# First layer's routing in pieces over two attention steps, and more places for the outputs of an expert layer's single blocks

**Trace summary.** How to read it: one execution, slowest core, us unless ns; L and a number is a source line. 1 busy time by engine, 2 the same in 40 slices (tenths; PEclk the granted TensorE clock), 3 DMA queues, 4 the chain that set the end, 5 groups by cost and what they waited for, 6 DMA issues and landing times.

```text
span 1054.1 us, 21432 instructions
## 1 busy us (share of the span) xinstructions
PE 965.7 (92%) x6330; PEld 695.2 (66%) x6330; DVE 691.8 (66%) x2589; ACT 631.3 (60%) x1945; POOL 650.7 (62%) x803
## 2 busy tenths in 40 slices
PE   5788799999998978999999999999898899999965
PEld 2565466666668976666665665556666788999955
DVE  6977777886773324867778677677885574445634
ACT  4348767767765546677776775766665564444432
POOL 4663588788756543676686668788746651555540
PEclk9789999999999999999999999999999999999997
DMA  9400202302337764033031230321222035787758
GB/s 292 78 7 1 47 27 62 73 26 60 84 104 181 216 204 117 6 75 65 16 70 25 46 70 26 70 56 50 55 66 68 31 102 136 227 231 226 214 168 240
DMA packets 95444, 103.20 MB, mean 98 GB/s; under 512 B 10095, under 2 KB 83030, under 8 KB 95088
## 3 DMA queue, kind: packets, MB, share of 16 engines
q1 hardware_dynamic: 88752, 89.36, 33.4%
q0 software_dynamic: 6592, 12.65, 3.5%
HBM read 77.54 MB, written 23.50 MB: 96 GB/s over the span
## 4 chain that ended last, share of the span: by engine, by line
PE 54%; DVE 18%; ACT 8%; POOL 7%; issue 6%; DMA 5%; SPq 1%; POOLq 0%; DVEq 0%; ACTq 0%
PE bank L1285 10%; PE bank L772 7%; PE bank L1314 7%; PE bank L783 7%; PE bank L1341 5%; DVE arena L1973 5%; ACT arena L1697 4%; PE bank L1329 4%; PE bank L1304 4%; PE bank L1364 3%; DMA expert_out<-RA 2%; DVE arena L1982 2%; DMA expert_out<-arena 2%; POOL arena L1071 2%; DVE arena L1873 2%
## 5 line engine op out<-in xcount | busy, mean ns | idle before, releaser
L1697 ACT ACTIVATE arena<-arena 128x128 f32<-128x128 f32 (+1 forms) x512 | 226.9, 446 | 102.1 <-DVE arena L1973 101.8
L1973 DVE CUSTOM_DVE_ANT_0 arena<-bank,arena 128x128 f32<-128x128 f32 (+1 forms) x512 | 183.1, 413 | 115.2 <-PE bank L1314 112.3
L1285 PE MATMUL bank<-arena 128*128 128x512 f32 x384 | 211.4, 637 | 7.7 <-ACT arena L1686 5.2
L1071 POOL TENSOR_TENSOR arena<-arena 128x512 f32<-128x512 f32 x128 | 133.3, 1045 | 127.8 <-ACT arena L1673 108.7
L1982 DVE COPY arena<-bank 128x384 f32<-128x384 f32 x256 | 130.1, 549 | 21.3 <-PE bank L1329 21.0
L1086 POOL TENSOR_TENSOR arena<-arena 128x512 f32<-128x512 f32 x128 | 129.8, 1050 | 1.3
L1673 ACT ACTIVATE arena<-bank 128x512 f32<-128x512 f32 x192 | 112.7, 587 | 27.7 <-PE bank L1285 27.4
L1329 PEld LDWEIGHTS bank<-const,arena 128*128 128x128 f32 x768 | 91.4, 142 | 55.6 <-issue 55.2
L738 POOL DMA_INDIRECT expert_out<-arena x71 | 71.3, 1005 | 90.8 <-DVE arena L868 40.5
L1314 PE MATMUL bank<-arena 64*128 64x128 f32 (+1 forms) x1024 | 118.5, 350 | 6.6 <-DVE arena L1973 6.0
L1341 PE MATMUL bank<-arena 128*64 128x256 f32 (+1 forms) x1024 | 112.2, 340 | 6.6 <-DVE arena L1982 6.2
(11 more groups left out here) (302 smaller groups left out, 1641.3 us busy)
## 6 DMA issues: line engine op xcount, KB each, us to landing
arena<-in_wp SPq DMA_DIRECT2D x40, 514.0 KB
arena<-recip_rows SPq DMA_DIRECT2D x30, 512.0 KB, 6.4
XN<-in_wp SPq DMA_DIRECT2D x24, 514.0 KB
arena<-expert_rows SPq DMA_DIRECT2D x46, 129.0 KB
arena<-in_b SPq DMA_DIRECT2D x64, 64.0 KB
arena<-expert_out SPq DMA_DIRECT2D x16, 256.0 KB, 5.2
expert_out<-fill SPq DMA_DIRECT2D x11, 338.6 KB
expert_rows<-fill SPq DMA_DIRECT2D x1, 2644.5 KB, 21.7
```

Of the source, the lines that this page charges most:

```text
L1071: pool.tensor_tensor(sq[:, i % 2], r, r, ALU.mult).then_inc(S["sq_done"], 1)
L1285: mm = pe.matmul(RING[bnk][:, :], xa[:, p, t * P:(t + 1) * P], wqkv[:, 512 * k:512 * k + 512], start=True, stop=True)
L1697: ins = act.activation(w, w, ACT.Exp, bias=nm[:, p, 16 * t + h:16 * t + h + 1], scale=-1.0, accum_out=den[:, p, 16 * t + h:16 * t + h + 1])
L1973: ins = v.tensor_tensor_reduce(out=SPb[:, c % 2, 384 * k + P * t:384 * k + P * t + n], in0=SBANK[k][:, P * t:P * t + n], in1=alibi[:, h, N ...
```

**Starting point.**

| what | value |
|---|---|
| time, median of 3 runs | 1060.05 us (1060.01 to 1069.24) |
| profiled execution, its own time | 1055.93 us |
| its span in the profile | 1054.1 us |
| TensorE matmul busy | 965.7 us, 92% |
| VectorE, ScalarE, GpSimd busy | 691.8, 631.3, 650.7 us |
| mean granted TensorE clock | 0.981 |
| HBM read, written | 77.54 MB, 23.50 MB |
| VectorE's waits for sends, second layer's experts (L859) | 41.2 us in 33 waits |
| the same, first layer's experts | 32.0 us in 19 waits |

**Task.**

```python
def reference(x, ...):
    xn = layernorm(x)
    s = L0_attention(xn)            # 16 heads of 64, 2 null keys, ALiBi, causal, l2-normalised q and k
    logits = xn @ gate_W + gate_b; top1 = argmax(logits)
    g = silu(sum over e of mask_e * (gelu(xn @ W1[e] + b1[e]) @ W2[e] + b2[e]))
    x = x + s * g
    xn = layernorm(x)
    s = L1_attention(xn)            # one head, causal, residual and layer norm inside
    gates = softmax(xn @ Wg); idx1, idx2 = the two best experts; w1, w2 = their shares
    # rows go to xe[e, position], position = count of earlier rows of that expert
    ye = gelu(xe @ W1[e] + b1[e]) @ W2[e] + b2[e]
    g = silu(ye[idx1, pos1] * w1 + ye[idx2, pos2] * w2)
    return x + s * g
```

**Change tried.** The routing of the first layer gets memory of its own behind the block tables, so that it shares none with the attention's second output buffer. It is cut into pieces of one to three instructions that stand behind `turned` in the parts of step 0 (`masks` in parts 0 to 2, ranks on TensorE in part 3, `totals` in 4, `counts` in 5 and 6, the first of `rows` in 7) and of step 1 (`rows`, `blocks`, `rows` in parts 0 to 4). ScalarE's wait for the slots in step 1 goes. GpSimd's eight scatters of step 1 come two at a time from its fifth square on.

Outputs and row numbers of single blocks get other places. In the first layer three more places are added and the nine single blocks are spread over seven; block 22 waits until blocks 15, 16 and 17 are sent. In the second layer each single block has its own place, so that none waits for a send, and its rows are loaded into a buffer of their own (`SROWS`) during the blocks of 256 rows.

```diff
@@ -38,6 +38,14 @@
 SMALL = tuple(tuple(range(n, n + NSMALL)) for n in NBIG)
 SMALL_OF_FOUR = ((), ())
 PERIOD = ((4, 11), (4, 27))
+
+
+NOWN = (3, NSMALL)
+PLACES = (tuple(j % 4 if j < 15 else (4, 5, 6, 3, 0, 1, 2, 4, 5)[j - 15] for j in range(NBIG[0] + NSMALL)),
+          tuple(j % 4 if j < NBIG[1] else 4 + j - NBIG[1] for j in range(NBIG[1] + NSMALL)))
+NPLACES = 4 + 1
+
+AGAIN = (22, None)
 assert all((u - NSMALL) % 2 == 0 for u in UNITS_OF) and (NBLK0, NBLK1) == (24, 40)
 NOROWS0 = UNITS_OF[0] * BLK
 
...
@@ -254,6 +262,9 @@
         at[0] = FC1 + NT * D
         DG = take(len(BYPE) * 4 * 2 * D).rearrange("p (q t k n) -> p q t k n", t=4, k=2, n=D)
         warm = take(1)
+
+        SROWS = take(NSMALL * ROW).rearrange("p (k d) -> p k d", k=NSMALL)
+        YROWS1 = take(NOWN[1] * ROW).rearrange("p (k d) -> p k d", d=ROW)
         LAST = (0, 1, 3, 2, 4, 6, 5, 7)
 
         def ffn_buffers(wb, b2b, xb, hT, xbT, yb, idx):
...
@@ -285,6 +296,7 @@
         rowtab0 = spare[0:1, SIZES[1] + SIZES[2]:SIZES[1] + SIZES[2] + NBLK0].bitcast(I32)
         rowtab = (rowtab0, rowtab1)
         TAB = (TAB0, [FX, UX, CGX, HALF, UNI, FIRST, STEPS, CMP, RSJ])
+        OWN = (RA[:, SIZES[5] + SIZES[6] + 4 * D:SIZES[5] + SIZES[6] + 4 * D + NOWN[0] * ROW].rearrange("p (k d) -> p k d", d=ROW), YROWS1)
         th = RA[:, SIZES[5] + SIZES[6]:SIZES[5] + SIZES[6] + 4 * D].rearrange("p (i n) -> p i n", i=2)
 
         LG0 = OT1[:, :, :].rearrange("p c n -> p (c n)")
...
@@ -420,48 +432,52 @@
         et = lambda x: x.rearrange("p (e t) -> p e t", e=E)
         cc = lambda lo, n: const[:, lo:lo + n]
 
-        def masks(v, link, mem, M1):
-
-            LG, EQ, TOT, INC, MX, KM, PZ, CNT, CMP = mem
+        def masks(v, link, parts):
+
             w8 = cc(C_W8, E).unsqueeze(1).to_broadcast([P, NT, E])
             up = lambda x: x.unsqueeze(2).to_broadcast([P, NT, E])
-            link(v.tensor_reduce(MX, te(LG), AX.X, ALU.max))
-            link(v.tensor_tensor(te(EQ), te(LG), up(MX), ALU.is_equal))
-            link(v.tensor_tensor(te(EQ), te(EQ), w8, ALU.mult))
-            link(v.tensor_reduce(KM, te(EQ), AX.X, ALU.max))
-            v.tensor_tensor(te(M1), te(EQ), up(KM), ALU.is_equal).then_inc(S["mask_ready"], 1)
-
-        def totals(v, mem, keep, before, total):
-
-            TOT = mem[2]
+            if 0 in parts:
+                link(v.tensor_reduce(MX0, te(LOG0), AX.X, ALU.max))
+            if 1 in parts:
+                link(v.tensor_tensor(te(EQ0), te(LOG0), up(MX0), ALU.is_equal))
+                link(v.tensor_tensor(te(EQ0), te(EQ0), w8, ALU.mult))
+            if 2 in parts:
+                link(v.tensor_reduce(KM0, te(EQ0), AX.X, ALU.max))
+                v.tensor_tensor(te(M1_0), te(EQ0), up(KM0), ALU.is_equal).then_inc(S["mask_ready"], 1)
...
+
             v.wait_ge(S["rank_full"], 1)
-            v.tensor_copy(keep, before[:, 0:256])
-            v.tensor_copy(et(TOT), te(total[:, 0:256]).rearrange("p t e -> p e t")).then_inc(S["rank_evac"], 1)
+            v.tensor_copy(RANK0, before[:, 0:256])
+            v.tensor_copy(et(TOT0), te(total[:, 0:256]).rearrange("p t e -> p e t")).then_inc(S["rank_evac"], 1)
             v.wait_ge(S["rank_evac"], 1)
 
-        def counts(v, link, mem):
-
-            LG, EQ, TOT, INC, MX, KM, PZ, CNT, CMP = mem
-            link(v.tensor_tensor_scan(INC, cc(C_RS, 256), TOT, 0.0, ALU.mult, ALU.add))
-            link(v.tensor_copy(CNT[:, 0:8], et(INC)[:, :, NT - 1]))
-            link(v.tensor_tensor(INC, INC, TOT, ALU.subtract))
-
-        def blocks(v, link, layer, held, nthr):
+        def counts(v, link, part):
+
+            if part == 0:
+                link(v.tensor_tensor_scan(INC0, cc(C_RS, 256), TOT0, 0.0, ALU.mult, ALU.add))
+            if part == 1:
+                link(v.tensor_copy(CNT0[:, 0:8], et(INC0)[:, :, NT - 1]))
+                link(v.tensor_tensor(INC0, INC0, TOT0, ALU.subtract))
+
+        def blocks(v, link, layer, held, nthr, parts=(0, 1)):
 
...
@@ -510,19 +526,20 @@
                 v.tensor_scalar(rowtab[layer][:, 0:n], RSJ[0:1, 0:n], float((NOROWS0, NOROWS)[layer]), None, ALU.min)\
                  .then_inc(S["tables_ready"], 1)
 
-        def rows(v, link, mem, M1, before, part):
-
-            LG, EQ, TOT, INC, MX, KM, PZ, CNT, CMP = mem
+        def rows(v, link, part):
+
             if part == 0:
-                link(v.tensor_tensor(te(LG), te(before), et(INC).rearrange("p e t -> p t e"), ALU.add))
-                link(v.tensor_tensor(EQ, LG, M1, ALU.mult))
-                link(v.tensor_reduce(PZ, te(EQ), AX.X, ALU.add))
+                link(v.tensor_tensor(te(ROWS0), te(RANK0), et(INC0).rearrange("p e t -> p t e"), ALU.add))
             if part == 1:
-                link(v.tensor_scalar(CNT[:, 24:32], TAB[0][1][:, 0:E], float(BLK), None, ALU.mult))
-                link(v.tensor_tensor(te(EQ), te(M1), CNT[:, 24:32].unsqueeze(1).to_broadcast([P, NT, E]), ALU.mult))
-                link(v.tensor_reduce(KM, te(EQ), AX.X, ALU.add))
-                link(v.tensor_tensor(KM, KM, PZ, ALU.add))
-                v.tensor_copy(slots[:, 0, :], KM).then_inc(S["slots_ready"], 1)
+                link(v.tensor_tensor(ROWS0, ROWS0, M1_0, ALU.mult))
+                link(v.tensor_reduce(PZ0, te(ROWS0), AX.X, ALU.add))
+            if part == 2:
+                link(v.tensor_scalar(CNT0[:, 24:32], TAB[0][1][:, 0:E], float(BLK), None, ALU.mult))
+                link(v.tensor_tensor(te(ROWS0), te(M1_0), CNT0[:, 24:32].unsqueeze(1).to_broadcast([P, NT, E]), ALU.mult))
+            if part == 3:
+                link(v.tensor_reduce(KM0, te(ROWS0), AX.X, ALU.add))
+                link(v.tensor_tensor(KM0, KM0, PZ0, ALU.add))
+                v.tensor_copy(slots[:, 0, :], KM0).then_inc(S["slots_ready"], 1)
 
 
...
@@ -664,13 +681,33 @@
                 return i * len(few) + (NBIG[layer] - len(few) + k)
             return i * (NBUF - len(few)) + (len(few) + q - k)
 
+        def place(layer, j, q):
+            return PLACES[layer][j] if isinstance(j, int) else q
+
+        def outputs(layer, j, q):
+            k = place(layer, j, q)
+            n = 1 if single(layer, j, q) else 2
+            return OWN[layer][:, k - NBUF, 0:D] if k >= NBUF else FFNB[layer][5][:, k, 0:n * D]
+
+        def numbers(layer, j, q):
+            k = place(layer, j, q)
+            n = 1 if single(layer, j, q) else 2
+            return OWN[layer][:, k - NBUF, D:D + 1].bitcast(I32) if k >= NBUF else FFNB[layer][6][:, k, 0:n]
+
+        def sent_by(layer, k, last):
+
+            return sum(16 if m in SMALL[layer] else 32 for m in range(last) if min(PLACES[layer][m], NBUF) == k)
+
+        def sender(layer, j, q):
+            return f"sent{min(place(layer, j, q), NBUF)}"
+
         def sends(layer, j, q, i):
 
-            before = layer * sum(16 if m in SMALL[0] else 32 for m in range(q, NBLK0, NBUF))
+            k = place(layer, j, q)
+            before = layer * sent_by(0, k, NBLK0)
             if isinstance(j, int):
-                return before + sum(16 if m in SMALL[layer] else 32 for m in range(q, j, NBUF))
-            n = 16 if q in SMALL_OF_FOUR[layer] else 32
-            return i * n + (before + 32 - n)
+                return before + sent_by(layer, k, j)
+            return i * 32 + before
...
@@ -682,6 +719,13 @@
                 src = xe[layer][bass.ds(row, n * BLK), :].rearrange("(t p) d -> p t d", p=P)
                 sp.dma_start(xb[:, q, 0:n], src).then_inc(S[f"rows_in{q}"], 16)
 
+            def load_single(k):
+
+                at_ = k + NBIG[1]
+                row = sp.value_load(rowtab[1][0:1, bass.ds(at_, 1)], min_val=0, max_val=NOROWS)
+                dst = SROWS[:, k] if isinstance(k, int) else SROWS[:, bass.ds(k, 1)].rearrange("p k d -> p (k d)")
+                sp.dma_start(dst, xe[1][bass.ds(row, BLK), :]).then_inc(S["single_rows"], 16)
+
             def load_weights(j, q, i):
...
@@ -692,7 +736,11 @@
 
                 sp.wait_ge(S["ye_evac"], j + (base + 1))
                 load_weights(j + NBUF, q, i + 1)
-                if more:
+                if layer and q == 1 and not isinstance(j, int):
+                    load_single(i)
+                if layer and isinstance(j, int) and last <= j < last + NSMALL - last // NBUF:
+                    load_single(j - last + last // NBUF)
+                if more and not (layer and single(1, j + NBUF + 2 if isinstance(j, int) else j, q)):
                     sp.wait_ge(S["xT_evac"], j + (base + 3))
                     load_rows(j + NBUF + 2, (q + 2) % NBUF, i + (q + 2 + NBUF) // NBUF)
 
...
@@ -729,15 +777,14 @@
                 step(j, j % NBUF, j // NBUF, j + NBUF + 2 < nblk)
 
         def ffn_send(pool, layer, nblk, base):
-            yb, idx = FFNB[layer][5:7]
-
             def send(j, q, i):
                 pool.wait_ge(S["ye_evac" if layer else "y_ready"], j + (base + 1))
                 pool.sem_inc(S["send_seen"], 1)
```

(113 more changed lines are left out.)

5 lines of the change are left out of this document (3 added, 2 removed).

**Effect.** Change in run time: -1.5%.

The changed kernel takes 1044.5 us (median of 4 runs, 1043.0 to 1050.97) against 1060.03 us for the kernel before (median of 4), a ratio of 0.9847 with a 95% interval of 0.981 to 0.9884; the two medians alone give 0.9853. Predicted were 1044 us. In every ratio of this document, executions more than 1.5% above the quickest of their kernel are left out, which are two in all (1063.7 and 1064.0 us, of the kernel with the routing alone). The profiled execution took 1045.1 us with a span of 1043.3 us. The span before was 1054.1 us, so the two profiles differ by 10.8 us and the medians by 15.5: the profiled execution of before, at 1055.93 us, is a quick one of its kind.

A forecast was written before the change was run, and what follows sets the result against it. The prediction took TensorE to bound the kernel in most places. Routing 6 us, first tail 6 and second tail 4 made 16 us, so 1060 - 16 = 1044 us, range 1037 to 1053.

The forecast's parts named there:

- TensorE is the bound in most places, and the change acts in steps 0 and 1 and in the two tails, where it isn't: Whole kernel: TensorE busy 20.00 of 20 us in steady attention; idle time to win in steps 0 and 1 and both tails.
- Routing gives back about 6 us of 8.3: Steps 0 and 1, 88 to 128 us: TensorE 8.3 us short of full; routing in VectorE's slack returns about 6 us.
- Some is lost to scatters, which start later: Steps 0 and 1: the rest of the 8.3 us goes to start-up work and later scatters; no separate size given.
- The first tail gives 6 us, the second 4: Tails of both layers' experts: of 9.2 and 6.9 us idle, 6 and 4 us come back once sends hold no buffers.
- 2.5 to 2.7 us that were forecast for after: Both tails: pace of each block with sends seven deep or never waited for, about 2.5 to 2.7 us.
- Weight loads close up: Both tails: named with pipeline filling and draining as why only 6 and 4 us are taken; no size of its own.
- A single block needs 1.16 + 1.36 us of TensorE: Tails: a block's TensorE work, 1.16 + 1.36 us, against 4.17 us for a send to land, so buffers come free late.
- Scatters hold the squares back by as much as the routing gives, and loads stretch each single block to the old pace, near 1062 us: Strongest counter-case: paired scatters delay GpSimd's squares in steps 1 and 2, closer weight loads slow tails; ends near 1062 us.

**Why the prediction came out right, and which of its terms did not.**

The gain has two causes, each of which was run alone. With the first layer's routing in pieces, VectorE no longer holds up the scores of the first attention step (step 0), which became 9.3 us shorter, while the next one became 5.0 us longer; the routing alone gave a ratio of 0.9916 (0.9885 to 0.9948), 5.5 to 12.2 us of 1059. With more places for their outputs, the single blocks at the end of each expert layer (the tails) no longer hold TensorE up behind their sends (8.4 and 6.4 us of its waits before), and the tails became 4.0 and 1.8 us shorter; the places alone gave 0.9938 (0.9913 to 0.9964), 3.8 to 9.2 us. The product, 0.9854, is close to the 0.9847 of the whole change.

- **"TensorE is the bound in most places, and the change acts in steps 0 and 1 and in the two tails, where it isn't": right.** Steps 2 to 5, which the change leaves alone, took 157.5 us before and 157.3 after.
- **"Routing gives back about 6 us of 8.3": near enough in the total, but what happens inside is larger both ways.** Step 0 became 9.3 us shorter (56.8 to 47.5 us from the first scores), since VectorE no longer stands in front of the scores with blocks of 2 to 4 us. The 8.3 us of idle time were read between 88 and 128 us, which leaves out the masks: they had cost TensorE a wait of 3.1 us before 88 us. Step 1 became 5.0 us longer (40.3 to 45.3). The net in the traces is 4.3 us to the end of step 1; the ratio of the routing alone says 5.5 to 12.2 us, its median 5.1.
- **"Some is lost to scatters, which start later": right in direction, and the largest loss that the traces show.** The slots are ready at 131.7 us in place of 116.7, and GpSimd then sends two scatters behind each of four squares: a square every 3.5 us. With one scatter for each square instead, one came every 2.26 us and step 1 took 39.8 us. Of the 5.5 us between the two, some 3.9 us are two waits of TensorE for VectorE, and the rest goes with the clock, which was 0.96 on the mean over the 45.3 us of step 1 and 1.00 over the 39.8. VectorE's pieces, still in place there, cost nothing visible.
- **"The first tail gives 6 us, the second 4": the step that failed.** The traces show 4.0 and 1.8 us, and the runs with the places alone 3.8 to 9.2 us for both. The terms were taken from TensorE's idle time in the tails (9.2 and 6.9 us) as if the sends were nearly all that stood in the way. The pace of the second tail, 2.69 us a block before, was already inside the 2.5 to 2.7 us that were forecast for after; it came out at 2.68. Its gain lies at the entry to the tail: from block 28 to block 31, the first single one, 10.0 us became 8.3. In the first tail 3.00 us a block went to 2.77, and some of that is clock: before, TensorE worked from 389 to 394 us at a mean clock of 0.66, behind a wait of 3.86 us, which costs at most 1.7 us (an estimate: 5 us times 0.34), and after the change it ran at 1.00 throughout.
- **"Weight loads close up": right, and it should have been a term of its own.** With the sends out of the way TensorE waits for the loads of weights and second bias, 4.5 to 5.9 us from issue to landing with only four buffers. With only half of each single block's weights loaded that became 2.9 to 3.4 us and a block 2.52 and 2.20 us; without the bias load as well, 2.09 and 1.96 us (one execution each).
- **"A single block needs 1.16 + 1.36 us of TensorE": too much.** With the loads cut down a block took 1.96 us in all. The eight instructions of the second product, read as 1.36 us from 389.33 us on, took 0.89 us elsewhere: the granted clock was 0.80 in the microsecond from 389 us and 0.50, that is 1.2 GHz, in the next. The row was one of a slow stretch and not the price of a block.
- **The sum.** The terms as traced, 4.3 + 4.0 + 1.8 us, with 1.4 us by which the first scores came earlier and less 0.7 us net elsewhere (1.3 us were lost among the blocks of 256 rows), make the 10.8 us between the two profiled spans; the medians differ by 15.5. The 1.4 us are no work of the change: from 30 us to the first scores the mean granted clock was 0.79 before and 0.89 after, and across all traces the first scores come at 61.2 to 61.6 us with 0.89, at 62.4 to 62.9 with 0.84 and at 63.0 to 64.3 with 0.79 or 0.80. The profiled execution of before (1055.93 us) is at the low end of that kernel's runs (1055.4 to 1065.2 in 21), and in which stages its slower executions spend the other 3 to 4 us no trace here shows. They have the lower clock: the seven quickest of the 21 have a mean of 0.982, the seven slowest 0.976, and lie 6.7 us apart. The four executions of the changed kernel show 0.980 to 0.991, the slowest of them (1050.97 us) the 0.980. So some of the 15.5 us goes with the clock, which no term of the forecast had. A tail forecast that was too large and a base that was higher than the traced execution made up for each other, and 1044 us hit partly by that luck.
- **"Scatters hold the squares back by as much as the routing gives, and loads stretch each single block to the old pace, near 1062 us": both effects came, and both were smaller than the gains.** The scatters cost step 1 its 5.0 us against 9.3 us won in step 0, and the second tail kept its old pace (2.69 and 2.68 us a block) but was entered 1.7 us sooner.

The Trainium skill, "DMA: Bandwidth & Descriptors", section "Anatomy of one DMA — SWDGE (gpsimd) path", gives a transfer issued through GpSimd a fixed part of about 2.0 us, most of it the confirmation that the last byte has landed, and a part that grows with the bytes. The loads here are issued by SyncE, so only the shape is compared, and it fits: with half the weight bytes the time to landing fell from 4.5 to 5.9 us to 2.9 to 3.4 us, and did not go below 2.9. The size does not follow from one transfer alone, as weights, bias, rows and sends were in flight together (the DMA engines were busy 0.76 of the time between 985 and 1010 us with full loads, 0.44 with half).

**What to carry to other kernels.**

Before a wait is removed, read the pace of the stage beside its idle time: where blocks already run at the pace expected of the next limit, only the entry to the stage can be gained. List what else has the same few buffers (here weights and bias, four deep) and take its time to landing as the next bound. When work is spread out on one engine, look at which engine gets its results later and all at once: two scatters behind each square cost 5 us of step 1, one behind each cost nothing there, but the last scatters then came so late that the experts' first loads gave part of it back. Before a duration is used as a price, read the granted clock at its place: the 1.36 us here were 0.89 us at full clock.

**What was not expected of the hardware.**

- A kernel of one core varied by about 1% from run to run: 1055.4 to 1065.2 us for the kernel before in 21 runs. A step's length read from marks inside the trace is steadier where the granted clock stays at 1.00 (step 5 took 37.6 to 37.9 us in all eight traces), so differences below 1% were read from such marks. Where TensorE has waited, that no longer holds: step 1 with the same work took 43.8 us at a mean clock of 1.00, 45.3 at 0.96 and 47.2 at 0.93.
- The load of a 64 KB bias, broadcast to all partitions and issued behind 257 KB of weights, was what TensorE waited for. Leaving it out took 0.43 us off a single block in the first tail and 0.24 us in the second (2.52 to 2.09, 2.20 to 1.96), in one execution each.
- A wait of TensorE's cost more than its length here. Behind waits of 3.86 us (first tail of the kernel before) and 2.75 us (step 1 of the changed kernel) its granted clock was 0.50, that is 1.2 GHz, for some microseconds of work.
